# Decays partly per token on ScalarE, VectorE operands in PSUM, reordered negations and doubled query buffers in a sequence-model, attention and router kernel

**Profile.** How to read it: one execution, slowest core, us unless ns; L and a number is a source line. 1 busy time by engine, 2 the same in 40 slices (tenths; PEclk the granted TensorE clock), 3 DMA queues, 4 the chain that set the end, 5 groups by cost and what they waited for, 6 DMA issues and landing times.

```text
span 208.3 us, 3442 instructions; the slowest of 8 cores (206.6 to 208.3 us)
## 1 busy us (share of the span) xinstructions
PE 154.9 (74%) x1312; PEld 128.1 (62%) x1312; DVE 144.7 (69%) x275; ACT 91.1 (44%) x155; POOL 121.5 (58%) x115
## 2 busy tenths in 40 slices
PE   0091068004838788889999993999999999999983
PEld 0091067004837788789999991986653557688740
DVE  5799999940556872686645699867458886736762
ACT  5678843387373524674612340522552524002350
POOL 4693999509999996099990793044157725701000
PEclk9997559755999999999999997599999999999995
DMA  4992000000000000006784499450281000000005
GB/s 65 247 277 122 3 0 3 0 2 0 3 0 0 3 0 3 0 9 203 207 215 178 150 255 194 118 205 0 51 211 41 3 0 0 3 0 0 0 3 201
DMA packets 8736, 15.49 MB, mean 74 GB/s; under 512 B 3024, under 2 KB 4304, under 8 KB 8720
## 3 DMA queue, kind: packets, MB, share of 16 engines
q1 hardware_dynamic: 8720, 15.27, 26.7%
HBM read 11.08 MB, written 1.05 MB: 58 GB/s over the span
## 4 chain that ended last, share of the span: by engine, by line
PE 51%; POOL 22%; DVE 10%; issue 8%; DMA 4%; ACT 3%; SPq 1%; DVEq 0%; POOLq 0%; ACTq 0%
POOL dec L450 5%; POOL e_re L463 4%; PE bank L1121 4%; POOL e_im L465 4%; POOL e_re L462 4%; PE bank L1268 4%; DMA wkv<-w_kv 4%; PE bank L1270 4%; PE bank L1269 4%; PE bank L1113 3%; PE bank L1145 3%; PE bank L1146 3%; PE bank L1147 3%; POOL e_im L467 2%; PE bank L1188 2%
## 5 line engine op out<-in xcount | busy, mean ns | idle before, releaser
L1091 PE MATMUL bank<-g_re,e_re 64*128 64x128 f32 (+1 forms) x256 | 28.4, 299 | 33.0 <-ACT x_t L584 14.2
L369 POOL TENSOR_TENSOR w_lo<-raw,w_hi 128x1024 fp32r<-128x1024 f32 x16 | 38.4, 2433 | 19.7 <-ACT w_hi L620 19.7
L1091 PEld LDWEIGHTS bank<-g_re,e_re 64*128 64x128 f32 x256 | 22.2, 208 | 34.5 <-issue 25.9
L1091 PE MATMUL bank<-g_im,e_im 64*128 64x128 f32 (+1 forms) x256 | 27.3, 290 | 0.0
L1091 PEld LDWEIGHTS bank<-g_im,e_im 64*128 64x128 f32 x256 | 22.0, 206 | 0.0
L835 DVE BATCH_NORM_STATS2 bst<-bank 128x6 f32<-128x512 f32 x20 | 12.8, 688 | 9.4 <-PE bank L1113 8.6
L1145 PE MATMUL bank<-xt_hi,w_hi 128*128 128x256 f32 x64 | 19.0, 297 | 0.0
L620 ACT ACTIVATE w_hi<-raw 128x1024 fp32r<-128x1024 f32 x16 | 16.5, 1052 | 5.6 <-DMA raw<-w_q 5.6
L813 DVE TENSOR_TENSOR g_re<-bank,k_re 128x480 f32<-128x480 f32 (+1 forms) x11 | 7.0, 639 | 16.7 <-PE bank L1091 16.7
L1146 PE MATMUL bank<-xt_lo,w_hi 128*128 128x256 f32 x64 | 18.4, 287 | 0.0
L1147 PE MATMUL bank<-xt_hi,w_lo 128*128 128x256 f32 x64 | 18.3, 286 | 0.0
(11 more groups left out here) (183 smaller groups left out, 411.1 us busy)
## 6 DMA issues: line engine op xcount, KB each, us to landing
raw<-w_q SPq DMA_DIRECT2D x8, 512.0 KB, 5.8
raw<-w_out SPq DMA_DIRECT2D x8, 512.0 KB, 4.7
q_stack<-q_hi SPq DMA_DIRECT2D x16, 128.0 KB, 3.1
q_stack<-q_lo SPq DMA_DIRECT2D x8, 128.0 KB, 2.3
out<-h SPq DMA_DIRECT2D x4, 256.0 KB, 2.1
c_all<-c_in SPq DMA_DIRECT2D x1, 640.0 KB, 6.5
wkv<-w_kv SPq DMA_DIRECT2D x1, 512.0 KB, 7.9
bo_all<-bo SPq DMA_DIRECT2D x1, 512.0 KB, 6.2
```

The source lines that it names most:

```text
L369: ops.tensor_tensor(w_lo[:, n % KD, :], raw[n % SLOTS][:, :], w_hi[:, n % KD, :].bitcast(F32), ALU.subtract)\
L1091: ins = mm(bank[u * 2 + h][:, cols], e1[c % E1_BUFS][rows, i, :], gt[u][rows, cols], start=first, stop=not first, skip_group_check=True)
```

**Old kernel.**

| | before |
|---|---|
| median of 3 runs | 209.25 us |
| profiled execution, span of the slowest core | 208.3 us |
| spans of the other cores | 206.6 to 206.9 us |
| TensorE matmuls busy | 154.9 us, 74% |
| VectorE busy | 144.7 us, 69% |
| GpSimd busy | 121.5 us, 58% |
| ScalarE busy | 91.1 us, 44% |

**Reference program.**

```python
# 1. state-space kernel of each channel, over N = 64 modes
dt = exp(log_dt); A = -exp(inv_A_real) + 1j * A_imag; dtA = A * dt
Cc = B * C * (exp(dtA) - 1) / A
h = 2 * real(einsum('chn,hnl->chl', Cc, exp(dtA * arange(1024))))
# 2. attention over layernorm(h): 32 heads, 8 groups of keys, causal
q, kv = layernorm(h) @ Wq, layernorm(h) @ Wkv
h = h + softmax(mask(q @ k.T) / sqrt(32)) @ v @ Wo + bo
# 3. router: top 8 of 64 experts, each a bias
s = softmax(layernorm(h) @ router.T + router_bias)
h = h + layernorm(h) * sum(top8(s)) + top8(s) @ expert_bias
```

**Modification.** The decays of chunks 0 to 2 and 6 to 10 are computed by ScalarE as one activation per token, `exp(ar * steps)` with `ar` as the scale; chunks 3 to 5 keep GpSimd's exponents and are taken at once. GpSimd does all eight `turn_part` first, then the sum of the channels (from VectorE), then three `exponents`, then all `powers`. ScalarE negates sines between the phases and, in the later loop, behind the copies of the sums; there are three buffers for them, four for `e1`, five for the fractions. VectorE does the fractions 1 to 4 before the coefficient tables and 5 to 7 before all coefficients. VectorE's normalisation of its own rows reads PSUM in four halves, the raw keys and values are corrected in place in PSUM, keys are written first, then their repeats, then the values. Each query group has its own high and low buffer, so the waits for the stacking transfers between the groups are gone.

```diff
 NRUN = NPH - PH_FIRST
-E1_BUFS = 3
-FRAC_BUFS = 4
-DEC_BATCHES = [(0, 3), (3, 5), (5, 7), (7, 9), (9, NCH)]
+E1_BUFS = 4
+NEG_BUFS = 3
+FRAC_BUFS = 5
+DEC_EARLY, DEC_BATCH = 3, 6
 ROOT2 = float(np.sqrt(2.0))
...
         bvr = sb("bvr", [P, 4, NC], stack=eb)
-        kv_mid = x_norm[:, 0, :].rearrange("p (g c) -> p g c", g=KVB)
         eb.close()
...
         colsum_kept = sem("colsum_kept")
-        kv_normed = sem("kv_normed")
+        keys_normed = sem("keys_normed")
+        keys_repeated = sem("keys_repeated")
+        values_normed = sem("values_normed")
         keys_turned = sem("keys_turned")
...
             return (j0 + k - 1) // PJ
-
-        def batch_of(c):
-
-            return [n for n, (c0, c1) in enumerate(DEC_BATCHES) if c0 <= c < c1][0]

...
                 pool.wait_ge(trig_ready, 3 * (part_of(c) + 2))
-                pool.wait_ge(decay_ready, batch_of(c) + 2)
+                pool.wait_ge(decay_ready, c + 2)
                 if c >= E1_BUFS:
...
                 pool.wait_ge(neg_ready, c + 1)
-                g.tensor_tensor(e1_im[u][:, 0:k, lo], sin_neg[c % 2][:, 0:k, :], dec[:, js, lo], ALU.mult).then_inc(e1_ready, 1)
+                g.tensor_tensor(e1_im[u][:, 0:k, lo], sin_neg[c % NEG_BUFS][:, 0:k, :], dec[:, js, lo], ALU.mult).then_inc(e1_ready, 1)

...
             pool.wait_ge(angle_ready, 1)
-            turn_part(0)
-            turn_part(1)
-            for c in range(0, 3):
+            for n in range(PHASE_PARTS):
+                turn_part(n)
+            pool.wait_ge(b_c_loaded, 32)
+            g.tensor_tensor(c_sum[:, :, :], c_all[:, 0, :, :], c_all[:, 1, :, :], ALU.add).then_inc(channels_summed, 1)
+            for c in range(DEC_EARLY, DEC_BATCH):
                 exponents(c)
-            for n in range(2, 5):
-                turn_part(n)
-            powers(0)
-            turn_part(5)
-            exponents(3)
-            exponents(4)
-            powers(1)
-            turn_part(6)
-            turn_part(7)
-            exponents(5)
-            exponents(6)
-            powers(2)
-            exponents(7)
-            exponents(8)
-            powers(3)
-            exponents(9)
-            exponents(10)
-            for c in range(4, NCH):
+            for c in range(NCH):
                 powers(c)
...
                 act.wait_ge(trig_ready, 3 * (part_of(c) + 2))
-                if c >= 2:
-                    act.wait_ge(e1_ready, 4 * c - 4)
-                a.activation(sin_neg[c % 2][:, 0:k, :], sin_t[:, j0:j0 + k, NPH - 1:PH_RUN:-1], ACT.Copy,
+                if c >= NEG_BUFS:
+                    act.wait_ge(e1_ready, 4 * (c - NEG_BUFS + 1))
+                a.activation(sin_neg[c % NEG_BUFS][:, 0:k, :], sin_t[:, j0:j0 + k, NPH - 1:PH_RUN:-1], ACT.Copy,
                              scale=-1.0).then_inc(neg_ready, 1)

-            def decays(n):
-
-                c0, c1 = DEC_BATCHES[n]
+            def decays_at_once(c0, c1):
+
                 js = slice(CHUNKS[c0][0], sum(CHUNKS[c1 - 1]))
-                act.wait_ge(exponents_ready, c1)
-                a.activation(dec[:, js, :], dec[:, js, :], ACT.Exp).then_inc(decay_ready, 1)
+                act.wait_ge(exponents_ready, c1 - c0)
+                a.activation(dec[:, js, :], dec[:, js, :], ACT.Exp).then_inc(decay_ready, c1 - c0)
+
+            def decays(c):
+
+                j0, k = CHUNKS[c]
+                for j in range(j0, j0 + k):
+                    ins = a.activation(dec[:, j, :], steps[:, NPH:NPH + L1], ACT.Exp, scale=sm["ar"][:, j:j + 1])
+                ins.then_inc(decay_ready, 1)

...

+            for c in range(DEC_EARLY):
+                decays(c)
             phases(0, frac_first[:, :, :], slice(0, NJ), slice(0, PH_FIRST))
...
             phase_part(0)
+            negate_sines(0)
             phase_part(1)
+            negate_sines(1)
             act.wait_ge(colsum_summed, 1)
...
             a.activation(rw_sum[:, :], bank[0][:, P:P + NE], ACT.Copy).then_inc(router_sum_kept, 1)
-            decays(0)
-            negate_sines(0)
-            negate_sines(1)
             for n in range(2, PHASE_PARTS):
                 phase_part(n)
-            decays(1)
-            negate_sines(2)
-            decays(2)
-            positions(0)
-            negate_sines(3)
-            decays(3)
-            positions(1)
-            negate_sines(4)
-            decays(4)
-            for c in range(2, NCH):
+                if n in (3, 5, 7):
+                    negate_sines(n // 2 + 1)
+            decays_at_once(DEC_EARLY, DEC_BATCH)
+            decays(DEC_BATCH)
+            for c in range(NCH):
                 positions(c)
-                if c + 3 < NCH:
-                    negate_sines(c + 3)
+                if c + DEC_BATCH + 1 < NCH:
+                    decays(c + DEC_BATCH + 1)
+                if c + 5 < NCH:
+                    negate_sines(c + 5)

...
                 act.wait_ge(query_summed, t + 1)
-                if t == REP:
-                    stacked_high(act, 0)
-                a.activation(q_hi[:, :, t % REP, :],
+                a.activation(q_high[t // REP][:, :, t % REP, :],
                              bank[4 + t % 4][:, 0:NT].rearrange("p (b t) -> p b t", b=NB), ACT.Copy).then_inc(query_high, 1)
...
             ch.mark(stt(s["xr"], grown, 1.0, s["tnh"], ALU.add, ALU.mult))
-            fraction(1)
-            ch.mark(tt(c_sum[:, :, :], c_all[:, 0, :, :], c_all[:, 1, :, :], ALU.add))
+            for n in range(1, 5):
+                fraction(n)
             dve.wait_ge(half_sine_ready, 2)
...
             ch.link(tt(e0_im[:, :, :], dec0, sin_t[:, :, 0:L0], ALU.mult))
-            fraction(2)
             fr, fi = bcast(priv["fr"], 2, L0), bcast(priv["fi"], 2, L0)
...

-                dve.wait_ge(angle_ready, min(c + 5, PHASE_PARTS + 1))
+                dve.wait_ge(angle_ready, PHASE_PARTS + 1)
+                dve.wait_ge(channels_summed, 1)
                 ch.mark(tt(both(k), table(tab_re), channels(c_sum[:, js, :]), ALU.mult))
...
             ch.wait()
-            for n in range(3, PHASE_PARTS):
-                if n >= 4:
-                    coefficients(n - 4)
+            for n in range(5, PHASE_PARTS):
                 fraction(n)
-            for c in range(PHASE_PARTS - 4, NCH):
+            for c in range(NCH):
                 coefficients(c)
...
             dve.wait_ge(rstd_ready, 1)
-            for b in range(NB):
-                dve.wait_ge(own_kept, 2 * b + 2)
-                ts(x_norm[:, b, :], x_tok[:, b, :], bmv[:, KVB + b, 0:1], bvr[:, 1, KVB + b:KVB + b + 1],
-                   ALU.subtract, ALU.mult).then_inc(own_normed, 1)
+            for n in range(2 * NB):
+                b, half = n // 2, n % 2
+                dve.wait_ge(own_kept, n + 1)
+                ts(x_norm[:, b, half * 512:(half + 1) * 512], bank[4 + n][:, :], bmv[:, KVB + b, 0:1],
+                   bvr[:, 1, KVB + b:KVB + b + 1], ALU.subtract, ALU.mult).then_inc(own_normed, 1)

...
                 dve.wait_ge(query_high, t + 1)
-                v.tensor_copy(q_bf[:, :, t // REP, t % REP, :], q_hi[:, :, t % REP, :].bitcast(F32))
+                v.tensor_copy(q_bf[:, :, t // REP, t % REP, :], bank[4 + t % 4][:, 0:NT].rearrange("p (b t) -> p b t", b=NB))

             def queries_low(t):
-                if t == REP:
-                    stacked_low(dve, 0)
-                tt(q_lo[:, :, t % REP, :], bank[4 + t % 4][:, 0:NT].rearrange("p (b t) -> p b t", b=NB),
-                   q_hi[:, :, t % REP, :].bitcast(F32), ALU.subtract).then_inc(query_low, 1)
+                tt(q_low[t // REP][:, :, t % REP, :], bank[4 + t % 4][:, 0:NT].rearrange("p (b t) -> p b t", b=NB),
+                   q_high[t // REP][:, :, t % REP, :].bitcast(F32), ALU.subtract).then_inc(query_low, 1)

...
             for b in range(KVB):
-                ch.mark(stt(kv_mid[:, b, :], colsum[:, :], bmv[:, b, 0:1], bank[b // 4][:, b % 4 * width:(b % 4 + 1) * width],
-                            ALU.mult, ALU.add))
+                raw_kv = bank[b // 4][:, b % 4 * width:(b % 4 + 1) * width]
+                ch.mark(stt(raw_kv, colsum[:, :], bmv[:, b, 0:1], raw_kv, ALU.mult, ALU.add))
             ch.wait()
-            for b in range(NB):
-                cols = slice(b * 2 * HD, (b + 1) * 2 * HD)
-                tt(kv_tok[:, b, :, :, :], kv_mid[:, :, cols].rearrange("p g (x w) -> p x g w", x=2),
-                   bcast(bcast(bvr[:, 1, 0:KVB], 1, 2), 3, HD), ALU.mult).then_inc(kv_normed, 1)
+
+            def tokens_of(x, h):
+
+                mid = bank[h][:, :].rearrange("p (g b x w) -> p b x g w", g=KVB // 2, b=NB, x=2)
+                gs = slice(h * KVB // 2, (h + 1) * KVB // 2)
+                return tt(kv_tok[:, :, x, gs, :], mid[:, :, x, :, :], bcast(bcast(bvr[:, 1, gs], 1, NB), 3, HD), ALU.mult)
+
+            for h in range(2):
+                tokens_of(0, h).then_inc(keys_normed, 1)
+            for h in range(2):
```

(45 more changed lines are left out.)

**After the run.** New time over old: 0.887, so faster.

| | before | after |
|---|---|---|
| median of the runs on one chip | 209.74 us | 185.81 us |
| ratio, 95% interval | | 0.887 (0.882 to 0.892) |
| profiled execution, span of the slowest core | 208.3 us | 184.1 us |
| spans of the other cores | 206.6 to 206.9 us | 181.5 to 183.3 us |

The account below looks back on a forecast made before the run. The prediction took GpSimd to set the order until 84 us, with TensorE following. From 209.25 us it subtracted 16 us for this stage and 2 us for what follows, giving 191 us, range 186 to 197.

Parts of the forecast that it names:

- The main cause: Stage up to 84 us, paced by GpSimd: fewer exponents and no wait for sines end it at 68 us, 16 less.
- Work on GpSimd: First stage: three exponent blocks stay on GpSimd, which removes 11 us; the sum of the channels adds about 1.3 us.
- Wait for wait: GpSimd's 8.2 us wait for sines goes; the fourth chunk waits for three decays made at once, at about 37.5 us.
- Small exponentials: ScalarE's token-by-token decays: 0.25 us per exponential, 4.5 us for the first three chunks, 3.1 us a chunk later.
- 2 us for all that follows: Behind the first stage: normalisation and keys get shorter, but TensorE and the weights bound much, so 2 us are counted.
- the normalisation: Behind the first stage: normalisation read from PSUM in halves takes 2.4 instead of 3.6 us.
- the keys: Behind the first stage: keys made first shorten the 3.3 us in front of their transposes by about 2 us.
- The rival that did not come: Sums over modes: waits hold TensorE at clock 0.50, matmuls end at 91 us, total 214 us; slower had chance 0.02.

Follow-up runs that it names:

- the first stage of the change alone: The kernel before with only the change's decays, GpSimd order, negated sines, fractions and channel sum: 193.96 us, ratio 0.922.

**Why the prediction was right, and where it was short.**

**The main cause, as predicted.** The forecast was 191 us with a range of 186 to 197; 185.81 us were measured, a ratio of 0.887 (0.882 to 0.892), just below the range. It said that GpSimd sets the order up to 84 us and that taking exponents from it and ending its wait for negated sines brings 16 us. That is the main cause of the gain: with the first stage of the change alone the kernel took 193.96 us, a ratio of 0.922 to the kernel before, or 16.3 us. In the traces of the kernel before and the changed one the stage on GpSimd fell from 74.6 to 56.9 us, of which 10.0 us were work and 7.7 us waits, and TensorE's last sum came 17.6 us earlier, so this term was 1.6 us too small.

**Work on GpSimd.** The forecast took 11 us off, for the exponents of eight of the eleven chunks, and put 1.3 us on, for the sum of the channels. The exponents fell from 15.5 to 4.35 us and the sum took 1.54. That held in size and in cause: with the exponents of five chunks given back to GpSimd in the changed kernel, its part of the stage grew by 5.7 us where 5.3 were counted, and the whole by 6.8 us.

**Wait for wait.** It was foreseen that the 8.2 us wait for the sines would go and a shorter one, for the three decays taken at once, would come. It came, 4.0 us long, and the fourth of the eleven chunks began at 35.8 us instead of the forecast 37.5. The place of the negations is not the main reason. Put early in the kernel before they brought 4.0 of 8.2 us, because GpSimd then stood 4.4 us for decays; put late in the changed kernel they cost nothing that can be measured. What counts by the traces is that ScalarE's phases ended at 31.8 instead of 44.0 us, its waits for fractions having fallen from 11.1 to 2.0 us. VectorE takes its fractions ahead of its coefficients, and GpSimd makes all phase products first, the last by 15.2 us instead of 33.5. No run changed these two orders alone, so this is read from the traces. The forecast had the phases end early, for the fourth chunk's decays at 37.5 us, but blamed the wait before on ScalarE's own phases and table load.

**Small exponentials.** The estimate for ScalarE's exponentials of 128x128 was 0.25 us each. Eighteen in a row took 5.35 us, 0.30 us each. That did no harm: ScalarE still waited 2.0 us for a fraction behind them.

**The step that missed: 2 us for all that follows.** The forecast counted 1.2 us for the normalisation and 2 for the keys, then cut the sum to 2 us, with the argument that TensorE and the weights bound the rest. The traces of the kernel before and the changed one show 6.6 us. (The ratios with and without these edits give 7.4 us, but the trace of the kernel without them has 1.4 us of a lower clock in its first stage; its trace gives 6.3 us.) The terms that were mis-sized or left out:

- The path to the keys on VectorE shrank by 4.4 us, from 9.9 to 5.5. 2.0 us of it are the copy of a query tile to bf16, which the forecast did not count at all, and 2.5 us the first products, 0.76 instead of 3.31 us, which are of the keys alone now, with those of the values, 0.74 us, behind the repeats. Both had read only SBUF while GpSimd split weights in SBUF, and the copy of 256 columns took 2.4 us where it takes 0.28 us beside an idle GpSimd. Of the 2.5 us, 0.75 are only moved behind the repeats; the remaining 1.8 came with the new place of the operands.
- TensorE was not the limit ahead of the keys: it stood there for 3.5 us, its clock fell to 0.50 meanwhile and stayed there until 134.5 us, so that 16 transposes took 3.65 us instead of 1.75. With the wait gone the fall of the clock went as well. That makes up most of the 2.3 us by which the stretch from the start of these transposes to the first products of keys and queries is shorter, 4.6 instead of 6.9 us.
- The normalisation of the own rows took 2.97 us instead of 3.60, not the 2.4 us forecast. TensorE's wait behind it, 0.7 us before, is gone, so it gave some 0.6 us and not 1.2.

The edits work together. The copy alone, moved to PSUM in the kernel before, brought 2.2 us, since the products behind it still met GpSimd and the repeats of the keys went from 1.81 to 3.98 us; the copy alone, moved back in the changed kernel, cost 3.0 us by the ratios and 2.5 us by the trace, its lower clock in the first stage left out. Neither is the 6.6 us of the whole part.

The Trainium skill, "SBUF — State Buffer", section "Who interferes with whom", describes this: VectorE and GpSimd share one pair of ports as an exclusive lock, which a VectorE copy or cast in a 2-port mode takes for its whole length, and which an instruction with two SBUF inputs needs against a GpSimd instruction that reads SBUF. The trace agrees: the cast that began at 114.35 us, 0.17 us into GpSimd's subtraction, ended at 116.73 us, and the subtraction at 116.59 us.

**The rival that did not come.** The forecast feared that waits hold TensorE at the clock of 0.50 throughout the sums over modes, for 214 us. In the changed kernel the clock was at 0.50 from 20 to 36 us, at a mean of 0.92 from 36 to 46 us, and at 1.00 from there to 66 us: once its first chunks had come, TensorE was busy for all of the 10 us from 36 us on and for 9.79 of the next 10.

**What stays open.** The separate buffers of the query groups were not tried by themselves; the trace of before shows no wait of ScalarE or VectorE for their transfers, so a gain from them is not seen. Keys and values corrected in PSUM, and keys, repeats and values in their new order, were not tried one by one either; their shares are read from the traces. Of the 6.8 us that the exponents given back cost, some 0.9 us lie behind the stage and are not traced to a wait.

**What to carry to other kernels.**

When one engine paces a stage, count its instructions and its waits apart, and for each wait ask what stood ahead of the releaser in its queue: here the late sines were a symptom, and by the traces the orders of VectorE and GpSimd, one and two steps upstream of ScalarE, were the cause. Look for one and the same small instruction at two durations, 0.28 and 2.4 us: set beside the other engines' instructions, it says which neighbour it collides with. Reading its operand from PSUM took it to 0.42 us here, and with that alone the kernel gained only 2.2 us, since the instructions behind it still read SBUF. Before crediting an edit with a difference between two kernels, compare the stages ahead of the edit too: here 1.4 us came from the granted clock there. Before writing off a later stage as bound by TensorE, look for its idle stretches there, and price each with the slow clock that follows.

**What the runs showed of the hardware.**

- A bf16 copy of 128x256 on VectorE took 0.28 us from SBUF beside an idle GpSimd, 2.38 to 2.44 us from SBUF beside a GpSimd subtraction of 128x1024, and 0.41 to 0.42 us from PSUM in either case (beside an idle GpSimd in the kernel before with only this copy moved to PSUM).
- With less waiting in the sums over modes, TensorE's clock took a value between its two levels in some profiled executions. It was 0.81 on all eight cores from 46 to 56 us with the first stage alone and with the query copy back in SBUF, and 1.00 on all eight in the changed kernel and with its sines negated late. Of the changed kernel with the query copy back in SBUF, two stretches:

```profile
46.00:56.00 10.00, 10.00 (x154) 10.00 (x153) 9.58 (x17) 6.37 (x17) 10.00 (x12) 0.81 0.01 2
56.00:66.00 10.00, 10.00 (x155) 10.00 (x154) 7.08 (x15) 3.32 (x7) 7.71 (x10) 0.82 0.01 2
```

At 0.81 TensorE is busy for all of 10 us with 154 matmuls, where the profiled core of the changed kernel, at 1.00, did 174 in 9.8 us; GpSimd still ended on time, at 63.7 against 64.0 us, but TensorE began the next stage at 68.5 instead of 67.1 us. So after the change the stage has hardly any reserve on TensorE left. The Trainium skill, "TensorE: Matmul & The Clock Gate", section "Seeing it yourself", names such a third level, 13/16 or 0.8125, and puts it down to a peak-current limit once three cores of a die run dense matmuls; the rows agree with the level, and no run here shows the cause.
